# Initial pass of a graph network: three row buffers, the weighting by the score on GpSimd, the long scan one tile behind the query scan

## The diff under test

A third buffer is added for the rows, the kept attributes and the destinations. The multiplication of the node rows by the score moves from VectorE to GpSimd. The flags for the two scans get separate copies in PSUM (`spread_q`, `spread_v`). VectorE's order per step becomes: score of tile j+1 (`scores`), flags of tile j+2 (`flags_of`), then addition and long scan of tile j (`sums`). The loops are unrolled by six tiles. The core of the diff:

```diff
+            cq_ready, q_done, chain, hold = (ring(n, 1)[0] for n in ("cq_ready", "q_done", "chain", "hold"))
+            er3 = [*er, sb("er2", [P, TC, WROW], F32, ctx)[:, :, :]]
+            ea3 = [*ea, sb("ea2", [P, TC, RBF], F32, ctx)]
+            di3 = [*di, sb("di2", [P, TC], I32, ctx)]
+            k13 = [*k1, sb("k12", [P, TC + 1], F32, ctx)]
+            CQW, CVW = GF * (TC + 1), (H + 1) * (TC + 1)
+            cq = psum[:, 0:CQW].rearrange("p (f t) -> p f t", f=GF)
+            cv = [psum[:, b * 512:b * 512 + CVW].rearrange("p (f t) -> p f t", f=H + 1) for b in (2, 5)]
...
+                def load(t):
+                    sp.wait_ge(er_used[t.b], t.m)
+                    sp.wait_ge(ea_ready[t.b], t.m)
+                    sp.dma_start(er3[t.b], er_v[:, bass.ds(t.k * TC, TC), :]).then_inc(er_in[t.b], 16)
+                    sp.wait_ge(qi_ready[t.h], t.n)
+                    sp.dma_start(pf_all[:, 2 + t.h, :], fill_v[:, bass.ds(t.k * (TC * H), TC * H)]
+                                 ).then_inc(fill_in[t.h], 16)
...
+                def weigh(t):
+
+                    prod = pf_all[:, t.h, :].rearrange("p (t f) -> p t f", f=H)
+                    pool.wait_ge(sc_ok[t.h], t.n + 1)
+                    nc.gpsimd.tensor_tensor(
+                        prod, er3[t.b][:, :, C_HC:C_G], sc[t.h][:, :].unsqueeze(2).broadcast_to([P, TC, H]), ALU.mult
+                    ).then_inc(t1_ok[t.h], 1)
...
+                def spread_v(t):
+
+                    act.wait_ge(flags_ready[t.b], t.m)
+                    act.wait_ge(v_done[t.h], t.n)
+                    nc.scalar.sem_inc(hold, 1)
+                    nc.scalar.copy(cv[t.h], flags(t.k, 1).unsqueeze(1).broadcast_to([P, H + 1, TC + 1])
+                                   ).then_inc(cv_ready[t.h], 1)
+
+                def spread_q(t):
+
+                    act.wait_ge(flags_ready[t.b], t.m)
+                    act.wait_ge(q_done, t.k + 1)
+                    nc.scalar.sem_inc(hold, 1)
+                    nc.scalar.copy(cq, flags(t.k, 1).unsqueeze(1).broadcast_to([P, GF, TC + 1])
+                                   ).then_inc(cq_ready, 1)
+                    act.wait_ge(fill_in[t.h], 16 * t.n)
+                    act.wait_ge(sc_ok[t.h], t.n)
+                    nc.scalar.copy(qi[t.h][:, 0:GF, 1:TC + 1],
+                                   pf_all[:, 2 + t.h, :].rearrange("p (t f) -> p f t", f=H)[:, 0:GF, :]
+                                   ).then_inc(qi_ready[t.h], 1)
...
+                with act.Fori(0, LOOPS) as i:
+                    for j in range(SIX):
+                        now, ahead = (Tile(i, x) if x < SIX else Tile(i + 1, x - SIX) for x in (j + 1, j + 2))
+                        keep(ahead)
+                        spread_v(now)
+                        spread_q(ahead)
+                        store(Tile(i, j))
...
-                        dve.wait_ge(sc_ok[h], n + 1)
-                        c.link(nc.vector.tensor_tensor(
-                            prod, row[:, :, C_HC:C_G], sc[h][:, :].unsqueeze(2).broadcast_to([P, TC, H]), ALU.mult))
...
+                def flags_of(c, t):
+
+                    keys, key = er3[t.b][:, :, C_SRC + 1], k13[t.b]
+                    dve.wait_ge(er_in[t.b], 16 * t.m)
+                    nc.vector.tensor_copy(key[:, 0:1], kc[:, :])
+                    nc.vector.tensor_copy(srcf[:, bass.ds(t.k * TC, TC)], keys)
+                    nc.vector.tensor_copy(logm[:, bass.ds(t.k * TC, TC)], er3[t.b][:, :, C_MULT])
+                    c.link(nc.vector.tensor_copy(key[:, 1:TC + 1], keys))
+                    nc.vector.tensor_copy(kc[:, :], key[:, TC:TC + 1])
+                    nc.vector.tensor_tensor(flags(t.k), key[:, 1:TC + 1], key[:, 0:TC], ALU.is_equal
+                                            ).then_inc(flags_ready[t.b], 1)
+
+                def scores(c, t):
+
+                    h, q_ = t.h, qi[t.h]
+                    prod = pf_all[:, h, :].rearrange("p (t f) -> p t f", f=H)
+                    dve.wait_ge(qi_ready[h], t.n + 1)
+                    c.link(nc.vector.tensor_copy(q_[:, 0:GF, 0], qc[:, 0:GF]))
+                    dve.wait_ge(cq_ready, t.k + 1)
+                    nc.vector.tensor_tensor_scan(flat(q_[:, 0:GF, :]), flat(cq), flat(q_[:, 0:GF, :]), 0.0,
+                                                 ALU.mult, ALU.add).then_inc(q_done, 1)
+                    dve.wait_ge(q_done, t.k + 2)
+                    nc.vector.tensor_copy(qc[:, 0:GF], q_[:, 0:GF, TC])
+                    c.link(nc.vector.tensor_tensor(
+                        prod[:, :, 0:GF], q_[:, 0:GF, 1:TC + 1].rearrange("p f t -> p t f"),
+                        er3[t.b][:, :, C_MULT + 1:C_HC], ALU.mult))
+                    nc.vector.tensor_reduce(sc[h][:, :], prod[:, :, 0:GF], AX, ALU.add).then_inc(sc_ok[h], 1)
+                    dve.wait_ge(sc_ok[h], t.n + 1)
+
+                def sums(c, t):
+
+                    h, v_ = t.h, v[t.h]
+                    prod = pf_all[:, h, :].rearrange("p (t f) -> p t f", f=H)
+                    dve.wait_ge(so_ready[h], t.n)
+                    nc.vector.tensor_copy(v_[:, :, 0], vc[:, :])
+                    c.link(nc.vector.tensor_copy(v_[:, H, 1:TC + 1], logm[:, bass.ds(t.k * TC, TC)]))
+                    dve.wait_ge(t1_ok[h], t.n)
+                    nc.vector.tensor_tensor(
+                        v_[:, 0:H, 1:TC + 1], prod.rearrange("p t f -> p f t"),
+                        er3[t.b][:, :, C_G:WROW].rearrange("p t f -> p f t"), ALU.add).then_inc(er_used[t.b], 1)
+                    dve.wait_ge(er_used[t.b], t.m + 1)
+                    dve.wait_ge(cv_ready[h], t.n)
+                    nc.vector.tensor_tensor_scan(flat(v_[:, :, :]), flat(cv[h]), flat(v_[:, :, :]), 0.0,
+                                                 ALU.mult, ALU.add).then_inc(v_done[h], 1)
+                    dve.wait_ge(v_done[h], t.n + 1)
+                    c.link(nc.vector.tensor_copy(vc[:, :], v_[:, :, TC]))
...
+                with dve.Fori(0, LOOPS) as i:
+                    c = Chain(dve, chain, i * per + 4)
+                    for j in range(1, SIX + 1):
+                        now, ahead = (Tile(i, x) if x < SIX else Tile(i + 1, x - SIX) for x in (j, j + 1))
+                        scores(c, now)
+                        flags_of(c, ahead)
+                        sums(c, Tile(i, j - 1))
```

More of the change, by code:

```diff
@@ L1234, in init_pass, with ring @@
             used = []
-            def two_(name):
-                used.extend(sem(f"{name}{h}_in", sems_ctx) for h in range(2))
-                return used[-2:]
+            def ring(name, k):
+                used.extend(sem(f"{name}{h}_in", sems_ctx) for h in range(k))
+                return used[-k:]
             clear_ctx.callback(cleared, used)
[L1241 to L1245, removed]
+            er_in, er_used, ea_ready, ea_sent, flags_ready = (ring(n, 3) for n in (
+                "er_in", "er_used", "ea_ready", "ea_sent", "flags_ready"))
+            fill_in, qi_ready, sc_ok, t1_ok, cv_ready, v_done, so_ready, so_sent = (ring(n, 2) for n in (
+                "fill_in", "qi_ready", "sc_ok", "t1_ok", "cv_ready", "v_done", "so_ready", "so_sent"))
+            cq_ready, q_done, chain, hold = (ring(n, 1)[0] for n in ("cq_ready", "q_done", "chain", "hold"))
[6 more added lines that the diff above has]
+            cv = [psum[:, b * 512:b * 512 + CVW].rearrange("p (f t) -> p f t", f=H + 1) for b in (2, 5)]
             er_v = wide.rearrange("(p t) f -> p t f", p=P)
@@ L1250, in init_pass, with __init__ @@
             dst_v = dst_s.rearrange("(p t) o -> p (t o)", p=P)
+            SIX = 6
+            LOOPS = (NT - 2) // SIX
+            assert SIX * LOOPS + 2 == NT
+            class Tile:
+                def __init__(self, i, j):
+                    self.k = SIX * i + j
+                    self.h, self.b = j % 2, j % 3
+                    self.n = (SIX // 2) * i + j // 2 + 1
+                    self.m = (SIX // 3) * i + j // 3 + 1
             block = ctx.enter_context(nc.Block())
@@ new lines, in _ @@
+                with sp.Fori(0, LOOPS) as i:
+                    for j in range(SIX):
+                        load(Tile(i, j))
+                for j in range(2):
+                    load(Tile(LOOPS, j))
+            @block.gpsimd
+            def _(pool):
+                def weigh(t):
[4 more added lines that the diff above has]
+                    ).then_inc(t1_ok[t.h], 1)
+                with pool.Fori(0, LOOPS) as i:
+                    for j in range(SIX):
+                        weigh(Tile(i, j))
+                for j in range(2):
+                    weigh(Tile(LOOPS, j))
@@ L1265, in _ @@
             @block.scalar
             def _(act):
[L1267 to L1314, removed]
+                def keep(t):
+                    act.wait_ge(er_in[t.b], 16 * t.m)
+                    act.wait_ge(ea_sent[t.b], 32 * t.m)
+                    nc.scalar.copy(di3[t.b][:, :], er3[t.b][:, :, C_DST].bitcast(I32))
```

(54 more changed lines are left out.)

## The computation

```python
gate = jax.nn.silu(edge_attr @ F1W + F1b) @ F2W + F2b
ei = emb[atom_z[src]]
ej = emb[atom_z[dst]]
gate = gate + (ei * (ej @ adapt)).sum(-1, keepdims=True)
cw = jnp.where(distances < CUT, 0.5 * (jnp.cos(jnp.pi * distances / CUT) + 1.0), 0.0)
mj = node_mult[dst]
msg = gate * h[dst] * (cw * mj)[:, None]
agg = jax.ops.segment_sum(msg, src, num_segments=N)
tot = jnp.clip(jax.ops.segment_sum(mj, src, num_segments=N), 1e-08, None)
h = _ln(h + agg / tot[:, None], gn, bn)
```

## The kernel as it stood

| | before |
|---|---|
| time, median of 3 runs | 14916.66 us |
| lowest and highest | 14883.72, 14917.52 us |
| profiled execution, time | 14888.96 us |
| profiled execution, span | 14887.1 us |
| VectorE busy | 7055.4 us, 47% |
| ScalarE busy | 4605.4 us, 31% |
| GpSimd busy | 9921.1 us, 67% |
| from 3500 to 3600 us | VectorE 78.97, ScalarE 39.50, GpSimd 0.00 us busy; DMA share 0.62, 247 GB/s |

### One profiled run, no edit

How to read it: one execution, slowest core, us unless ns; L and a number is a source line. 1 busy time by engine, 2 the same in 40 slices (tenths; PEclk the granted TensorE clock), 3 DMA queues, 4 the chain that set the end, 5 groups by cost and what they waited for, 6 DMA issues and landing times. The chain is left out here.

```text
span 14887.1 us, 86649 instructions
## 1 busy us (share of the span) xinstructions
PE 2632.1 (18%) x17725; PEld 1921.4 (13%) x17725; DVE 7055.4 (47%) x10087; ACT 4605.4 (31%) x5307; POOL 9921.1 (67%) x10069
## 2 busy tenths in 40 slices
PE   7688888700000000100000100000100000000000
PEld 3366666500000000100000100000100000000000
DVE  8666666677734444444444444444444444311112
ACT  7655555533322222222222222222222222111111
POOL 2277777700177777677777677777677777577776
PEclk9967676655555555555555555555555555555555
DMA  8033333366423333233333233333233332111111
GB/s 311 22 103 104 105 104 104 104 256 252 172 89 95 94 95 94 70 92 95 94 92 95 67 96 94 95 94 92 70 92 96 94 96 91 37 40 42 39 42 37
DMA packets 687000, 1471.85 MB, mean 99 GB/s; under 512 B 312628, under 2 KB 397300, under 8 KB 672228
## 3 DMA queue, kind: packets, MB, share of 16 engines
q1 hardware_dynamic: 275206, 694.30, 13.6%
q0 software_dynamic: 347104, 503.20, 12.9%
q10 hardware_dynamic: 64638, 273.82, 4.6%
HBM read 925.19 MB, written 545.37 MB: 99 GB/s over the span
## 5 line engine op out<-in xcount | busy, mean ns | idle before, releaser
L1417 POOL DMA_INDIRECT arena<-node_rows,di x6272 | 6002.6, 957 | 2026.9 <-issue 1999.4
L1504 DVE SCALAR_TENSOR_TENSOR arena<-ea,arena 128x1120 f32<-128x1120 f32 x224 | 299.3, 1336 | 3960.9 <-DMA arena<-node_rows,di 3960.9
L901 POOL DMA_INDIRECT edge_rows_by_src<-rows_pl,pos_pl x1568 | 1780.6, 1136 | 512.3 <-issue 477.3
L1417 POOL DMA_INDIRECT arena<-source_rows,pair_i x1568 | 1479.5, 944 | 544.4 <-issue 498.9
L1555 DVE TENSOR_TENSOR_SCAN v<-banks,v 128x1421 f32<-128x1421 f32 (+1 forms) x280 | 869.7, 3106 | 1453.2 <-ACT v L1439 1445.5
L1651 PE MATMUL banks<-ident,vc 128*49 128x128 f32 x6 | 2.5, 421 | 8233.9 <-DVE diag L1667 8233.9
L1449 ACT ACTIVATE banks<-d 128x28 f32<-128x28 f32 x224 | 44.3, 198 | 4274.6 <-DVE d L1535 4274.6
L1651 PEld LDWEIGHTS banks<-ident,vc 128*49 128x49 f32 x6 | 0.9, 157 | 8235.6 <-issue 8235.6
L1461 ACT COPY so<-v 128x1372 f32<-128x1372 f32 (+1 forms) x280 | 759.8, 2714 | 181.4 <-DVE v L1555 181.4
L1632 POOL DMA_INDIRECT fx<-state_rows,fix_i x6 | 5.7, 947 | 1158.0 <-POOLq L1568 1052.0
L1510 DVE TENSOR_TENSOR_SCAN banks<-banks,qi 128x1392 f32<-128x1392 f32 x224 | 686.7, 3065 | 7.7
(11 more groups left out here) (354 smaller groups left out, 12301.3 us busy)
## 6 DMA issues: line engine op xcount, KB each, us to landing
state_rows<-so ACTq DMA_DIRECT2D x336, 700.0 KB, 3.2
arena<-fill_rows SPq DMA_DIRECT2D x280, 672.0 KB, 6.1
ea<-edge_attr_by_src SPq DMA_DIRECT2D x224, 560.0 KB, 3.5
arena<-node_rows,di POOLq DMA_INDIRECT x6272
arena<-edge_rows_by_src SPq DMA_DIRECT2D x28, 2408.0 KB, 8.0
er<-edge_rows_by_src SPq DMA_DIRECT2D x28, 2408.0 KB, 8.1
dst_fill_rows<-zeros_cn SPq DMA_DIRECT2D x56, 1134.0 KB
new_d_pl<-dst_fill_rows SPq DMA_DIRECT2D x196, 324.0 KB, 3.2
```

The source lines that it names most:

```text
L901: nc.gpsimd.indirect_dma_start(out=wide, out_offset=bass.IndirectOffsetOnAxis(ap=pos[q][:, j:j + 1], axis=0), in_=rows[q][:, j, :], in_off ...
L1417: nc.gpsimd.indirect_dma_start(out=out, out_offset=None, in_=src, in_offset=bass.IndirectOffsetOnAxis(ap=idx, axis=0)).then_inc(m["g_lande ...
L1504: nc.vector.scalar_tensor_tensor(gh[:, :, 0:RBF], ea[h][:, :, 0:RBF], 0.1, gh[:, :, 0:RBF], ALU.mult, ALU.add).then_inc(m["rows_used"][h], 1)
```

## On the chip

New time over old: 0.9896, so faster.

With the change the kernel takes 14,751.51 us in the median (14,740.65 to 14,764.55, 4 runs), against 14,912.28 us (14,883.72 to 14,917.52, 4 runs) for the kernel before on the same chip: a ratio of 0.9896, with a 95% interval of 0.9879 to 0.9914. That is 161 us less. The profiled span is 14,738.8 us.

What follows compares the result with a forecast made beforehand. VectorE was taken to set the initial pass's pace: 12.8 us of its work plus GpSimd's hold-up gave 14.4 to 15.9 us a tile, middle 15.2, so 144 us less, about 14,775 us, range 14,640 to 14,850.

Steps and rivals of the forecast that it cites:

- The wait for ScalarE's copies: Initial pass, each tile: VectorE's 3.13 us standstill until ScalarE has spread flags and copied query rows would go.
- VectorE's own work, without the multiplication: Initial pass: 5.37 us before the multiplication, 6.51 after it and 0.96 for the flags, 12.8 us a tile.
- The row load: Initial pass: refill of a freed row buffer, nearly critical, landing after 8.0 us where the flags want it after 8.7.
- the allowance: Initial pass: 0.4 us a tile added to 12.8 us, giving 13.2 us if GpSimd works freely beside VectorE.
- the factor of two: GpSimd's multiplication in the initial pass: its length bounded by VectorE's 1.56 us and twice it.
- lock a shared port pair: GpSimd and VectorE in SBUF: the Trainium skill's lock for a whole instruction, cited without a row showing it.
- The sum: Initial pass: 14.4 to 15.9 us a tile, middle 15.2; 56 x 2.6 = 144 us less, about 14,775 us.
- the hold-up: Initial pass: GpSimd's multiplication likeliest delays VectorE operations behind it, putting much of its 1.56 us to twice that back.
- the free case: Initial pass: GpSimd works freely beside VectorE, 13.2 us a tile, total about 14,660 us; called doubtful.
- The way to a slower kernel: Initial pass: GpSimd multiplication over 5 us blocks VectorE, plus late rows: 18.6 us a tile, about 14,965 us; slower 0.04.

## Afterwards

### Why the prediction was right

The main cause: the new order takes away VectorE's wait for ScalarE's copies, which stood in every tile (3.15 us, 176.2 us over the pass) because the flags, ScalarE's copies and the query scan of a tile followed one another. With the new order and its buffers, and the multiplication still on VectorE, a tile took 13.95 us in place of 17.77, and the kernel 199 us less than before. Moving the multiplication to GpSimd then gave some of it back: the tile took 14.75 us and the kernel 161 us less than before (14,751.5 after 14,912.3 us). What VectorE's copy ahead of the query scan waited for, in the kernel before and in the kernel after (us, times):

```profile
L1344 DVE COPY qi<-qc x56: 195/199/202, 2985.9 to 3963.5; 128x32 f32<-128x32 f32 x56
its engine sat idle before it (us, times) until:
  ACT qi L1287: 176.2, 56
...
L1394 DVE COPY qi<-qc x56: 195/199/204, 2986.0 to 3802.6; 128x32 f32<-128x32 f32 x56
its engine sat idle before it (us, times) until:
  ACT qi L1334: 6.9, 2
  DVE vc L1422: 4.4, 9
```

The third buffer was not tried without the new order. Before, VectorE waited for rows only once, 9.9 us ahead of the first tile, so a buffer by itself had no wait for rows to take away. Of the 3.82 us that a tile lost with the multiplication on VectorE, some 3.1 are the wait for ScalarE and some 0.3 a pause of VectorE behind its own long scan (21.2 us in the pass before, 4.4 in that run); where the rest went stays open.

- The wait for ScalarE's copies was said to go. Right: in the trace after, ScalarE's two copies run under VectorE's addition, and the query scan follows the long scan directly.
- VectorE's own work, without the multiplication, was said to leave 12.8 us a tile. Nearly right: with no multiplication on any engine a tile took 12.58 us. The 12.8 were read from a tile of 17.53 us; the tile ahead of it took 18.03 us, since VectorE paused 0.62 us and not 0.15 ahead of its flags, and this pause shrank too.
- The row load was said to become nearly critical (8.7 us for a load of 8.0), with 0.4 us a tile allowed for writes beside it. Nearly critical is right, the allowance was too large. The rows land after 8.1 us in the kernel after, and after 8.2 us with no multiplication, at the pace of 12.58 us. In that run they were there 0.6 us before the flags in one tile (3504.66 and 3505.30 us), and VectorE waited for rows only 10.2 us in the whole pass, 9.8 of them ahead of the first tile. What became slower is above all the store of the sums. The DMA issues between 3300 and 3600 us (KB each, us to landing), the store in the kernel before, then three kinds in the kernel after:

```profile
state_rows<-so ACTq DMA_DIRECT2D x17, 700.0 KB, 3.1
...
er<-edge_rows_by_src SPq DMA_DIRECT2D x13, 2408.0 KB, 8.1
...
state_rows<-so ACTq DMA_DIRECT2D x20, 700.0 KB, 6.6
arena<-fill_rows SPq DMA_DIRECT2D x20, 672.0 KB, 10.2
```

  The store of the sums took 3.1 us to land before and takes 6.6 now, with the DMA engines busy for 0.81 of the time instead of 0.62 (from 3500 to 3600 us), and neither VectorE nor ScalarE waits for it.
- GpSimd's multiplication would hold up the VectorE operations behind it and put much of its length back, taken as 1.56 to 3.1 us, middle 2.3. Right, and this is what kept the prediction from the 14,660 us that it gave for a GpSimd that works freely. GpSimd takes 2.44 us for it, and VectorE's copy of the source keys, which starts at most 0.5 us behind it, ends with it and takes a median of 2.27 or 2.40 us (on its two lines) in place of 0.18. With the multiplication left out altogether the tile was 2.17 us shorter. That the middle of 2.3 came so near is partly luck: no row before showed GpSimd at such work, and the factor of two on VectorE's 1.56 us was a guess. That the overlap is the cause, and not GpSimd's work as such, was shown by starting the same multiplication (2.44 us) beside the long scan: copy 0.18 us, scan unchanged at 3.12, tile 12.62 us, kernel 266 us less than before. Nor is it that the copy reads rows that have just landed: with no multiplication it read them 0.8 us after they landed, as in the change, and took 0.18 us, and GpSimd's last multiplication of the pass held up a copy that reads no rows (2.42 us).
- The Trainium skill (SBUF — State Buffer, section "SBUF: two separate sides") has GpSimd and VectorE lock a shared port pair for a whole instruction, against VectorE operations in a two-port mode or with two SBUF inputs. The traces agree: the copy ends 0.03 to 0.05 us after GpSimd's instruction in all 54 tiles in which it is long (in one, 3512.08 and 3512.05 us), and the long scan, whose flags come from PSUM and which so has one SBUF input, isn't held up at all. No run here had a scan with both inputs in SBUF, so that it is PSUM which frees the scan is the page's reason and not shown.
- The sum: the predicted 14.4 to 15.9 us a tile are 12.8 us of VectorE work plus 1.56 to 3.1 for the hold-up, middle 15.2; the allowance of 0.4 us for late rows stands in the free case alone (13.2 us). Measured were 12.58 plus 2.17, 14.75 us. So both terms were right to about 0.2 us and both too long. Over 56 tiles the 0.45 us between the two sums are 25 us, close to the distance of the predicted 14,775 from 14,751.5 us. The fuller start of the new order, which puts the first long scan 12.6 us later, had no term: by the pace alone the kernel would have lost 170 us and not 161.
- The way to a slower kernel needed a multiplication of over 5 us and late rows; it took 2.44 us, and the rows came in time. Still, the move to GpSimd alone, in the old order, does make the kernel slower: 55 us more than before, 18.75 us a tile, since VectorE then waits 2.61 us where it multiplied for 1.56.

### What to carry to other kernels

Work given to GpSimd isn't free because VectorE doesn't wait for its result: look at what VectorE does in the same microseconds, for a small copy that is recorded far too long is a stall that counts as busy time. Here the offload of 1.56 us cost 2.2 us a tile beside small SBUF copies and almost nothing (0.04 us) beside a scan that reads PSUM, so the start of GpSimd's instruction is worth a wait of its own. The larger gain came from reordering: when one engine waits for another inside a tile, make the other's input one tile earlier, and check that the load which refills a freed buffer still fits the shorter period.

### What the runs showed of the hardware

- A copy of one float a partition beside GpSimd's multiplication isn't held up, while the next one, of 28 floats, is, until GpSimd ends. The recorded start of GpSimd's instruction is not quite where the hold begins: a copy of 28 floats 0.01 us behind it took 0.17 us (2991.42 and 2991.41 us), while the first one to start 0.06 us or more behind it was held each time. The one-float copy was still free when it started 0.19 to 0.32 us behind, in four tiles of the kernel after. One of them:

```profile
3465.28 2.44 POOL L1295 TENSOR_TENSOR arena<-er,sc 128x1344 f32<-128x1344 f32 x1 [12.46 <-DVE sc L1403]
3465.48 0.15 DVE L1381 COPY k<-kc 128x1 f32<-128x1 f32 x1 [0.28 <-DMA arena<-edge_rows_by_src]
3465.59 2.17 DVE L1382 COPY srcf<-arena 128x28 f32 x1
```

  The Trainium skill (VectorE: DVE Perf Modes, section "Mode 2×_2P — use both read ports for one tensor") describes a mode that reads the two halves of one tensor through both ports. A copy of one float has no halves, which would fit; no run here tried other lengths, so the reason is not shown.
- GpSimd's multiplication of 1,344 floats a partition takes 2.44 us, VectorE's 1.56: a ratio of 1.57.
- At 12.6 us a tile the DMA engines are busy for 0.95 of the time and move 350 GB/s (from 3500 to 3600 us, with the multiplication beside the scan), against 0.62 and 247 GB/s before. VectorE is still 95% busy there; how much faster the pass could go before the transfers set its pace wasn't tried.
